# First attention: one two-bank piece per step for the rough scores, and transfers that zero the max rows

**Profile.** The page is one execution under the profiler, slowest core; times in us unless marked ns, Lnnn a source line. Parts: engine busy times, 40 slices in busy tenths (PEclk is TensorE's granted clock), DMA queues, the critical chain, the costliest instruction groups (busy, mean ns, idle before and its releaser), DMA issues. The chain is left out here.

```text
span 2460.6 us, 31084 instructions
## 1 busy us (share of the span) xinstructions
PE 2012.8 (82%) x8676; PEld 1242.6 (50%) x8677; DVE 1291.5 (52%) x2882; ACT 779.8 (32%) x1288; POOL 811.1 (33%) x624
## 2 busy tenths in 40 slices
PE   4499906888988739991568999999978999999986
PEld 4266603455544526661454555555536555555455
DVE  3322233677777422222655666666655666666525
ACT  1022203455555312220322333333421333333312
POOL 2200051122112320005202555555521555555631
PEclk9999957899998759996767999999989999999998
DMA  7311122131221541112223122222031222222101
GB/s 314 129 60 60 60 73 43 26 52 27 27 37 16 234 159 60 60 62 79 93 46 78 47 50 52 52 52 52 14 77 24 52 52 52 51 51 51 28 1 45
DMA packets 85575, 159.78 MB, mean 65 GB/s; under 512 B 14880, under 2 KB 49264, under 8 KB 83184
## 3 DMA queue, kind: packets, MB, share of 16 engines
q1 hardware_dynamic: 63216, 127.25, 19.8%
q0 software_dynamic: 6144, 16.79, 2.1%
q10 hardware_dynamic: 16128, 14.69, 1.7%
HBM read 69.34 MB, written 27.39 MB: 39 GB/s over the span
## 5 line engine op out<-in xcount | busy, mean ns | idle before, releaser
L1589 POOL TENSOR_TENSOR mla_PS<-mla_PS,mla_PT 128x1024 f32<-128x1024 f32 x192 | 458.2, 2386 | 240.5 <-ACT mla_PT L1865 238.0
L1997 DVE TENSOR_REDUCE mla_MXP<-PS 128x1 f32<-128x512 f32 x512 | 342.5, 688 | 231.5 <-PE PS L1668 226.6
L1865 ACT ACTIVATE mla_PT<-PS 128x1024 f32<-128x1024 f32 x256 | 262.6, 1026 | 393.9 <-PE PS L1687 393.5
L1696 PE MATMUL PS<-mla_PT,mla_CN 128*64 128x512 f32 x1024 | 277.2, 620 | 0.2
L1668 PE MATMUL PS<-mla_KH,mla_QH 113*128 113x512 f32 x512 | 213.1, 454 | 34.1 <-DVE mla_MXP L1997 17.9
L387 DVE COPY moe_HT<-PS 128x512 f32<-128x512 f32 x96 | 66.4, 692 | 319.1 <-PE PS L512 313.0
L1687 PE MATMUL PS<-mla_QH,mla_KH 113*128 113x512 f32 x512 | 213.0, 416 | 0.3 <-ACT mla_QH L1852 0.3
L1687 PE MATMUL PS<-mla_QL,mla_KH 113*128 113x512 f32 x512 | 204.1, 399 | 0.0
L1687 PE MATMUL PS<-mla_QH,mla_KL 113*128 113x512 f32 x512 | 203.2, 397 | 0.0
L1668 PEld LDWEIGHTS PS<-mla_KH,mla_QH 113*128 113x128 f32 x512 | 90.4, 192 | 198.5 <-DVE mla_MXP L1997 132.7
L540 POOL DMA_INDIRECT XN<-slots_out,moe_PO x32 | 31.4, 982 | 477.1 <-DMA slots_out<-moe_YS 460.4
(11 more groups left out here) (271 smaller groups left out, 3182.9 us busy)
## 6 DMA issues: line engine op xcount, KB each, us to landing
W<-in_W_dram SPq DMA_DIRECT2D x8, 2048.0 KB
moe_W<-in_W_dram SPq DMA_DIRECT2D x8, 2048.0 KB
moe_XS<-slots_in SPq DMA_DIRECT2D x100, 128.0 KB, 2.0
slots_out<-moe_YS ACTq DMA_DIRECT2D x96, 128.0 KB, 1.7
mla_QH<-mla_SH SPq DMA_DIRECT2D x64, 128.0 KB, 2.4
mla_KH<-mla_SH SPq DMA_DIRECT2D x64, 128.0 KB, 2.4
mla_QL<-mla_SL SPq DMA_DIRECT2D x64, 128.0 KB, 2.5
mla_KL<-mla_SL SPq DMA_DIRECT2D x64, 128.0 KB, 2.4
```

What stands on the lines that cost most here:

```text
L1589: pool.tensor_tensor(PS[:, :], PT[:, slot(0), :] if k == 1 else PS[:, :], PT[:, slot(k), :], ALU.add).then_inc(s_ps.handle, 1)
L1696: ins = pe.matmul(bank(6)[h * DKVL:(h + 1) * DKVL, :], CN[:, b, k, 0:DKVL], PT[:, slot(k), h * HB:(h + 1) * HB], start=(k == 0), stop=(k = ...
L1865: act.activation(PT[:, slot(k), :], banks(st_bank(s, 0), 2)[:, :], ACT.Exp, scale=MLA_SCALE).then_inc(s_p.handle, 1)
L1997: dve.tensor_reduce(MXP[:, n // NPC, c, h, t:t + 1], bank(piece_bank(n))[:, :], AX_X, ALU.max).then_inc(s_mx.handle, 1)
```

**Starting point.**

| What | Value |
|---|---|
| Time of the kernel, median | 2459.08 us |
| Profiled execution, its span | 2462.45 us, 2460.6 us |
| TensorE, VectorE, ScalarE, GpSimd busy, whole span | 82%, 52%, 32%, 33% |
| First and last start of a rough-score matmul | 416.1 us, 787.4 us |
| Stretch 590 to 640 us: TensorE, VectorE, ScalarE, GpSimd busy | 44.98, 36.53, 26.35, 9.27 us |
| Granted clock of TensorE in that stretch | 0.97 |
| Idle of TensorE's weight load before the rough scores, ended by a maximum | 48.7 us (piece without mask) and 38.7 us (masked) |
| One key tile's value products in the timeline at 593.75 us | 1.06 us |

**Reference program.**

```python
q = (x @ Wq).reshape(B, T, H, Dh)          # B 2, T 1024, H 16, Dh 16
k = (x @ Wk).reshape(B, T, H, Dh)
v = (x @ Wv).reshape(B, T, H, Dh)
scores = jnp.einsum('bthd,bshd->bhts', q, k)
mask = jnp.tril(jnp.ones((T, T), dtype=scores.dtype))
scores = scores * mask                     # later keys score 0, they are not left out
attn = jax.nn.softmax(scores / T ** 0.5, axis=-1)
out = jnp.einsum('bhts,bshd->bthd', attn, v).reshape(B, T, H * Dh)
return out @ Wo
```

**Change tried.**

- Block 1: a piece is one head's scores of a 128-query tile against all its keys (640, 768, 896 or 1024), in two matmuls over banks 0 and 1 together; one masked maximum reads both banks. Before, that was an unmasked maximum over 512 keys and a masked one over the rest.
- Block 0: a piece is two heads, one in each bank.
- A group has 24 pieces in place of 44, one per slot (two in slots 8 and 9). Every piece takes both banks, so a piece may be written when the piece just before it has been read; only ahead of the first group do the pieces alternate between banks 0-1 and 4-5.
- The max rows are zeroed by four transfers per group from group 2 on, ahead of the row placements in SyncE's queue, and the memsets of VectorE go.

```diff
-    per_slot = {s: 2 for s in range(FROM, NSL)} | {s: 1 for s in range(FROM + 4, FROM + 8)} | {s: 2 for s in range(6)}
+    pieces = [(0, t, (h, h + 2)) for t in range(4) for h in range(2)] + [(1, t, (h,)) for t in range(4) for h in range(HG)]
+    NPC0 = 8
+    per_slot = {s: 1 for s in range(FROM, NSL)} | {s: 2 for s in range(FROM, FROM + 2)} | {s: 1 for s in range(6)}
...
+        rough_banks = lambda H, n: banks(4 if H == 0 and n < begin[0] and n % 2 else 0, 2)
...
                     if G >= 2:
                         sp.wait_ge(s_st.handle, s_st.at(NSL * (G - 1)))
+                        sp.wait_ge(s_nm.handle, s_nm.at(8 * (G - 1)))
+                        for h in range(HG):
+                            sp.dma_start(f32(QT[max_row(h), G % 2, h, :]), g.Z[0:SEQ // D, :]).then_inc(s_zero.handle, 16)
...
                 def rough_scores(H, ns):
                     for n in ns:
...
-                        if NPC * H + n >= 2:
-                            pe.wait_ge(s_mx.handle, s_mx.at(NPC * H + n - 1))
+                        read = n - 1 if H == 0 and n < begin[0] else n
+                        if NPC * H + read >= 1:
+                            pe.wait_ge(s_mx.handle, s_mx.at(NPC * H + read))
                         i = 4 * q + t
-                        out = bank(n % 2)[:, 0:len(hs) * w].rearrange("p (h k) -> p h k", k=w)
-                        for m, h in enumerate(hs):
+                        out = rough_banks(H, n)
+                        parts = [(m, h, 0, (t + 1) * P) for m, h in enumerate(hs)] if q == 0 else [(0, hs[0], 0, HB), (1, hs[0], HB, (t + 1) * P)]
+                        for m, h, k0, w in parts:
...
                 def maxima(H, ns):
                     for n in ns:
...
-                        if k0 + w == (4 * q + t + 1) * P:
-                            seen = SEEN[:, HB - w:HB]
-                            for m, h in enumerate(hs):
-                                part = bank(n % 2)[:, m * w:(m + 1) * w]
-                                ins = dve.tensor_tensor_reduce(part, part, seen, 1.0, LEAST, ALU.mult, ALU.max, MX[:, q, c, h, t:t + 1])
-                        else:
-                            ins = dve.tensor_reduce(MX[:, q, c, hs[0], t:t + 1], bank(n % 2)[:, 0:w], AX_X, ALU.max)
+                        w = (4 * q + t + 1) * P
+                        for m, h in enumerate(hs):
+                            part = rough_banks(H, n)[:, m * HB:m * HB + w]
+                            ins = dve.tensor_tensor_reduce(part, part, SEEN[:, SEQ - w:SEQ], 1.0, LEAST, ALU.mult, ALU.max, MX[:, q, h, t:t + 1])
...
-                        if s in (7, 14) and 2 <= G + 1 < NG:
-                            clear_max_rows(G + 1, (7, 14).index(s))
```

More of the change, by code:

```diff
@@ L562, in attention_stage @@
     NROW = 16 * 6 * 2
[L564 to L573, removed]
-            else:
-                out += [(t, whole, whole * HB, rest, (h,)) for h in range(HG)]
-        return out
-    pieces = [(q,) + p for q in range(2) for p in pieces_of_block(q)]
+    pieces = [(0, t, (h, h + 2)) for t in range(4) for h in range(2)] + [(1, t, (h,)) for t in range(4) for h in range(HG)]
     NPC = len(pieces)
-    NPC0 = sum(1 for p in pieces if p[0] == 0)
+    NPC0 = 8
     FROM = 8
-    per_slot = {s: 2 for s in range(FROM, NSL)} | {s: 1 for s in range(FROM + 4, FROM + 8)} | {s: 2 for s in range(6)}
-    assert sum(per_slot.values()) == NPC and sum(per_slot[s] for s in range(FROM, FROM + 8)) == NPC0
+    per_slot = {s: 1 for s in range(FROM, NSL)} | {s: 2 for s in range(FROM, FROM + 2)} | {s: 1 for s in range(6)}
+    assert sum(per_slot.values()) == NPC and sum(per_slot[s] for s in range(FROM, FROM + 8)) >= NPC0
     ordered = list(range(FROM, NSL)) + list(range(0, 6))
@@ L628, in attention_stage @@
         D1, D2, RC = sb("D1", [P, 4, HG]), sb("D2", [P, 4, HG]), sb("RC", [P, 4, HG])
-        MX, MB, E0 = sb("MX", [P, 2, 2, HG, 4]), sb("MB", [P, P + 4]), sb("E0", [P, 2, HG, 4])
-        SEEN = sb("SEEN", [P, HB])
+        MX, MB, E0 = sb("MX", [P, 2, HG, 4]), sb("MB", [P, P + 4]), sb("E0", [P, 2, HG, 4])
+        SEEN = sb("SEEN", [P, SEQ])
+        rough_banks = lambda H, n: banks(4 if H == 0 and n < begin[0] and n % 2 else 0, 2)
         SLOW = sb("SLOW", [P, P])
@@ L788, in rough_scores @@
                     for n in ns:
-                        q, t, _, k0, w, hs = pieces[n]
+                        q, t, hs = pieces[n]
                         if n == 0:
                             pe.wait_ge(s_rows.handle, s_rows.at(NROW * (H + 1)))
-                        if n in (0, NPC0) and H >= 2:
-                            pe.wait_ge(s_zero.handle, s_zero.at(4 * (H - 2) + (2 if n == 0 else 4)))
-                        if NPC * H + n >= 2:
-                            pe.wait_ge(s_mx.handle, s_mx.at(NPC * H + n - 1))
+                            if H >= 2:
+                                pe.wait_ge(s_zero.handle, s_zero.at(64 * (H - 1)))
+                        read = n - 1 if H == 0 and n < begin[0] else n
+                        if NPC * H + read >= 1:
+                            pe.wait_ge(s_mx.handle, s_mx.at(NPC * H + read))
                         i = 4 * q + t
-                        out = bank(n % 2)[:, 0:len(hs) * w].rearrange("p (h k) -> p h k", k=w)
-                        for m, h in enumerate(hs):
-                            ins = pe.matmul(out[:, m, :], QT[:, H % 2, h, i * P:(i + 1) * P], KT[:, H % 2, h // 2, k0:k0 + w], start=(m == 0),
-                                            stop=(m == len(hs) - 1))
+                        out = rough_banks(H, n)
+                        parts = [(m, h, 0, (t + 1) * P) for m, h in enumerate(hs)] if q == 0 else [(0, hs[0], 0, HB), (1, hs[0], HB, (t + 1) * P)]
+                        for m, h, k0, w in parts:
+                            ins = pe.matmul(out[:, m * HB:m * HB + w], QT[:, H % 2, h, i * P:(i + 1) * P], KT[:, H % 2, h // 2, k0:k0 + w], start=True, stop=True)
                         ins.then_inc(s_sh.handle, 1)
@@ L817, in scores_of @@
                         pe.wait_ge(s_p.handle, s_p.at(NSL * G + s - 1))
+                    elif s == 1:
+                        pe.wait_ge(s_mx.handle, s_mx.at(begin[0]))
                     c0 = columns(q, j)
@@ L1051, in _ @@
                     if t == 1:
-                        dve.tensor_copy(SEEN[:, 0:3 * P].rearrange("p (n k) -> p n k", k=P), bcast(one, 1, 3)).then_inc(s_c.handle, 1)
-                        dve.tensor_copy(SEEN[:, 3 * P:HB], g.C[:, C_LOW:C_LOW + P]).then_inc(s_c.handle, 1)
+                        dve.tensor_copy(SEEN[:, 0:SEQ - P].rearrange("p (n k) -> p n k", k=P), bcast(one, 1, TB - 1)).then_inc(s_c.handle, 1)
+                        dve.tensor_copy(SEEN[:, SEQ - P:SEQ], g.C[:, C_LOW:C_LOW + P]).then_inc(s_c.handle, 1)
                         dve.tensor_tensor(SLOW[:, :], g.C[:, C_LOW:C_LOW + P], ident, ALU.subtract).then_inc(s_c.handle, 1)
@@ L1062, in maxima @@
                     for n in ns:
-                        q, t, c, k0, w, hs = pieces[n]
+                        q, t, hs = pieces[n]
                         dve.wait_ge(s_sh.handle, s_sh.at(NPC * H + n + 1))
-                        if k0 + w == (4 * q + t + 1) * P:
-                            seen = SEEN[:, HB - w:HB]
-                            for m, h in enumerate(hs):
-                                part = bank(n % 2)[:, m * w:(m + 1) * w]
-                                ins = dve.tensor_tensor_reduce(part, part, seen, 1.0, LEAST, ALU.mult, ALU.max, MX[:, q, c, h, t:t + 1])
-                        else:
-                            ins = dve.tensor_reduce(MX[:, q, c, hs[0], t:t + 1], bank(n % 2)[:, 0:w], AX_X, ALU.max)
+                        w = (4 * q + t + 1) * P
+                        for m, h in enumerate(hs):
+                            part = rough_banks(H, n)[:, m * HB:m * HB + w]
+                            ins = dve.tensor_tensor_reduce(part, part, SEEN[:, SEQ - w:SEQ], 1.0, LEAST, ALU.mult, ALU.max, MX[:, q, h, t:t + 1])
                         ins.then_inc(s_mx.handle, 1)
@@ L1080, in block_max @@
                     if q == 0:
-                        dve.tensor_scalar(r32(mb_view), MX[:, 0, 0], 0.0, None, ALU.max).then_inc(s_mb.handle, 1)
+                        dve.tensor_scalar(r32(mb_view), MX[:, 0], 0.0, None, ALU.max).then_inc(s_mb.handle, 1)
                     else:
-                        dve.scalar_tensor_tensor(r32(mb_view[:, :, 0:3]), MX[:, 1, 0, :, 0:3], 0.0, MX[:, 1, 1, :, 0:3], ALU.max, ALU.max)
-                        dve.scalar_tensor_tensor(r32(mb_view[:, :, 3:4]), MX[:, 1, 0, :, 3:4], g.C[:, C_FLOOR:C_FLOOR + 1], MX[:, 1, 1, :, 3:4],
-                                                 ALU.max, ALU.max).then_inc(s_mb.handle, 1)
+                        dve.tensor_scalar(r32(mb_view[:, :, 0:3]), MX[:, 1, :, 0:3], 0.0, None, ALU.max)
```

(1 more changed line is left out.)

**Predicted.** No engine alone was taken to bound the first attention, but the TensorE-VectorE exchange over rough banks. Longer turns less savings added 3 to 4 us per group, 8 groups, about 26 us: 2485 us, range 2452 to 2515.

**After the run.** New time over old: 1.0219, so slower.

The changed kernel takes 2514.15 us (median of 8 runs, 2509.9 to 2518.76) against 2459.78 us for the kernel before in the same runs: a ratio of 1.0219, with a 95% interval of 1.0206 to 1.0232. The profiled execution has a span of 2516.1 us, 55.5 us over the 2460.6 us of before. All of it lies in the first attention: its last exponential starts at 867.5 us, where before it started at 812.3 us. A group of the kernel before has 40 pieces (12 of block 0 and 28 of block 1), not the 44 named with the change.

What follows compares the result with a forecast made beforehand.

Steps and rivals of the forecast that it cites:

- The mechanism: First attention's exchange: with both banks in one piece, VectorE can't read one bank while TensorE fills the other.
- The size: First attention: 3 to 4 us added per group after the savings, 8 groups, about 26 us in all.
- the added wait: First attention: TensorE waits some 1 us in each of eleven pairs of slots, against about 8 us per group before.
- eleven pairs of slots: First attention, per group: each pair becomes 3.5 to 4.2 us long; slots 1-6 and 8-13 ran at about 3.4.
- the savings of about 5 us: VectorE, per group: about 3 us from merged maxima, and perhaps 2 us of the memsets' 3.6 us on the path.
- The 3 to 4 us "after the savings": First attention: net time added per group once VectorE's savings are counted, in 8 groups.
- The turn itself: Rough piece over both banks: second matmul and longer maximum make it turn round in 1.4 to 2.0 us.
- The saving of the memsets: VectorE, six groups: four memsets of 0.912 us go, saving 3.6 us, perhaps 2 us of it on the path.
- The merged maxima: Block 1: sixteen plain maxima of 0.688 us per group merge into masked ones of 0.82 to 1.20, saving about 3.
- The strongest case for the other side: Rough pieces: lighter VectorE releases each before TensorE returns, saving about 1.5 us per group, about 2447 us; faster had 0.24.
- Late transfers: Zeroing of the max rows: the prediction held that the transfers should be early enough to hide; no size given.

**Why the prediction was wrong in its size.**

The main cause of the slower time is that the changed kernel keeps all rough pieces of the loop on one pair of banks, so that TensorE and VectorE take turns. To free a second pair, two heads' scores were written into one bank, the second over the first, which by itself left the time nearly as it was (2517.97 us). With that pair in use for the rough pieces and all else kept, the kernel took 2431.0 us: 87 us less, more than the whole loss of 54 us.

- The mechanism was forecast rightly: with both banks in one piece, TensorE would wait behind the pieces of even slots, where only the next slot's scores hide the maximum. The measured slots 1, 3, 5, 9, 13, 15 and 23 grew by 0.9 to 1.8 us each.
- The size was wrong. The forecast was 3 to 4 us per group, 26 us in all (2485 us); measured were 8.3 us per group (56.7 against 48.4 us, mean of the first seven). The last exponential came 55.1 us later: the seven groups add 58.3 us and the last 2.7 us, while the first exponential of the loop came 5.9 us earlier. Of that, 2.8 us lie between the first rough matmul and it, where the pieces alternate over two pairs of banks.
- The step that failed is the size of the added wait, above all in block 0. The prediction gave eleven pairs of slots 3.5 to 4.2 us each, whatever the block. The eight pairs of slots with block 1's pieces came to 4.1 us on average (3.7 before), which fits. But slots 8 to 13, mostly block 0, took 16.0 us, 5.3 us a pair, where they had taken 10.7 us, 3.6 a pair. In waits, the forecast was about 8 us per group becoming 11; the weight loads ahead of the rough matmuls waited 8.8 us per group for a maximum before and 13.5 us after, and the matmuls themselves another 2.1 and 7.9 us. In block 0 a piece holds two masked maxima, nothing is merged, and slots 8 and 9 make two turns each. With block 0 alone put back on single banks in turn, the kernel took 2490.2 us, which gives back 24 of the 54 us (some of it perhaps by a higher clock); the other 30 us stay with the long pieces of block 1.
- The sum did not hold together. The waits of the forecast differ by 3 us per group (11 against 8) before any saving; the savings of about 5 us (3 from the merging, 2 from the memsets) would have taken that below zero. Its pairs of slots, 3.5 to 4.2 against 3.4 us eleven times, give 1 to 9 us. The 3 to 4 us "after the savings" follow from neither.
- The turn itself was estimated at up to 2.0 us; for 1024 keys it took 2.11 us (from one rough matmul to the next, with a maximum of 1.23 us and 0.14 us to read its result).
- The saving of the memsets was not there. Of them, 2 us per group were taken to be on it: with the zeroing transfers in place of the memsets, and nothing else changed, the kernel took 2459.61 us, a ratio of 1.0 (0.9989 to 1.0011). The merged maxima were to save 3 us of VectorE per group, and this was nearly right: 2.6 us by the durations of single instructions, 1.8 us by VectorE's busy time, in which overlapping ends count once; what it is worth on the path no run shows by itself. A 1024-key maximum takes 1.233 us, against 0.688 us and 0.695 us for its two halves before. Merging two into one thus saves 0.15 us (0.688 + 0.695 - 1.233). The Trainium skill ("VectorE: DVE Perf Modes", section "The TRN2 errata") gives an fp32 add of two tensors (N + 151) cycles at 0.96 GHz; as an estimate from that page, 1.22 us for 1024 and 0.69 us for 512 elements, with one fixed part of 0.16 us saved by a merger. The masked maxima are another operation, but the trace agrees closely (1.233, 0.695 and 0.15 us).
- The strongest case for the other side was that a lighter VectorE would release every piece before TensorE comes back for it, for about 2447 us. Here this happened only with a second pair of banks: the waits of the rough matmuls and their weight loads for a maximum fell from 171.4 us on one pair to 16.5 us, and the time fell to 2431.0 us, 29 us under the kernel before, though with the scores of one head of each pair lost. The Trainium skill ("Perfetto Trace Analysis", section "Matmuls") says that independent matmul groups should rotate through different PSUM banks, so that the reading of one overlaps the matmuls of the next. The kernel with the second pair and the same kernel on one pair agree with it: 87 us lie between them.

Late transfers are ruled out for the changed kernel: every wait of its rough matmuls that the trace lists ends with a maximum. How much of the loss a lower clock adds was not separated by a run. The third group, at 0.97 after and 0.96 before, is 7.2 us longer without it; three groups at 0.86 to 0.88 after, 0.92 to 0.97 before, are 9.6 to 10.2 us longer, so an estimate from these groups is that about 9 of the 58 us go with the lower clock.

**What to carry to other kernels.**

When pieces are made larger so that one instruction reads two banks, count the sets of buffers that are left before the saved instructions: here the maxima took 1.8 us less of VectorE's busy time per group, and the group became 8.3 us longer, mostly by the turns between two engines. Size a hand-over by the full turn (fill, read, release) at the place where the producer has least other work, and do so for every kind of piece; here the six slots with mostly block 0, which merged nothing, grew by 5.3 us and the other eighteen by 3.3 us. Work taken off an engine that waits at that point, as the memsets here, was worth nothing.

**What was not expected of the hardware.**

Writing two heads' scores into one bank, the second over the first, and reading that bank twice in one exponential cost no time that the slots show: those of the kernel with this alone agree with those of the changed kernel to 0.01 us, and the exponential over 1024 values took 1.02 us in both. Four transfers per group that zero one partition's row of 1024 values each, in place of memsets that kept VectorE busy for 21.9 us, took no time off or onto the path of the kernel before (2459.61 against 2460.36 us).
